# Edge MLP of a graph network: edge attributes stacked on 128 partitions, two parts of h as one stationary operand, register values masked

## The chip, the cores and the metric

One core of one Trainium2 chip runs the whole program. The metric is the device time of one execution in microseconds (us), median of several. Engines are named as in the profile: PE (TensorE matmul), PEld (its weight loads), DVE (VectorE), ACT (ScalarE), POOL (GpSimd), SP (SyncE). A name with a q behind it (PEldq, POOLq) is that engine's sequencer, which runs register, branch and wait instructions.

## The reference

Four graph layers, each with a residual and a layer norm, over 6250 nodes with 64 features and 200000 edges sorted by destination. The change lies in the second layer, the edge MLP, and in helpers that all layers use.

```python
def _L1_gnn_ref(x, edge_index, edge_attr, u, batch, W1, b1, W2, b2):
    src, dst = edge_index
    edge_input = jnp.concatenate([x[src], x[dst], edge_attr, u[batch[src]]], axis=-1)
    h = jax.nn.relu(edge_input @ W1 + b1)
    agg = jax.ops.segment_sum(h, dst, num_segments=x.shape[0])
    new_input = jnp.concatenate([x, agg, u[batch]], axis=1)
    return jax.nn.relu(new_input @ W2 + b2)

x = _layernorm(x + _L0_gnn_ref(x, src, dst, L0_gnn_W, L0_gnn_b))         # 3 sums over the graph
x = _layernorm(x + _L1_gnn_ref(x, edge_index, edge_attr_64, ...))        # the edge MLP
x = _layernorm(x + _L2_gnn_ref(x, src, dst, edge_weight, L2_gnn_gamma))  # 2 weighted sums
x = _layernorm(x + _L3_gnn_ref(x, edge_index, ...))                      # 1 sum
```

## The kernel before, in words

The program runs in stages with a barrier between them. Two of them matter here.

**The build of the dense matrices** (150 to 2541 us of the span). Edges are turned into dense count and weight matrices, so that the other layers are plain matmuls. There are 1250 groups of 5 destination nodes; a group takes 1 or a larger odd number of "quads" of edge columns, 1808 quads in all. For each quad POOL (`take`, L569) subtracts the start keys, DVE makes the one-hots (`hots`, L816) and their weighted planes (`weights`, L823) into one of two slots, and PE multiplies (`pair`, 2 matmuls at L1496 and 12 at L1504); ACT copies a finished group out of its bank (L1266, L1267). DVE may be two quads ahead of PE (`SLOTS = 2`), POOL eight quads ahead of DVE (`QRING = 8`), PE four groups ahead of ACT (`TURN = 4`). How many quads a group has is known only at run time: each engine that needs it reads numbers from SBUF into registers. PE does that in `groups`, once for a turn of four groups (5 values by `bounds_of`, 312 turns and one last turn of two groups with 3 values). POOL does it once for a span of ten groups (11 values by `bounds_of`, 10 by `deltas_of`, 125 spans). ACT reads one value for each group with `load`. All go through the helpers `load` (the read shows as L338) and `loads` (L342).

**The edge MLP** (3430 to 6100 us of the span). 196 slabs of 1024 edges; `CHUNKS = 8` tiles of 128 edges each. POOL gathers the source part of z from the DRAM table, 8 indirect DMAs for a slab (`mlp_gathers`, L612) into one of `RING = 4` buffers. PE (`z_of`) adds up the destination part in a PSUM bank with 24 bf16 products (L1423 to L1425, one-hots as the stationary operand) and the edge attributes with 8 f32 products (L1428, which the trace shows as 16 matmul instructions): stationary is a 64x128 tile of `ea_sb`, moving is `W1c`, 64x64. DVE adds the gathered part (L892), makes the next slab's transposed one-hots (L872, for which PE's next `z_of` waits), and together with ACT (L1321, L1322: relu) splits h into three bf16 parts (L899, L903, L905). PE (`windows_of`, L1437) multiplies the parts with one-hots into a window of 128 nodes, 24 products for a slab: stationary `parts` 128x64, moving 128x128. DVE adds the window into ACC (L879) and writes the indices of the slab four further on (L908), for which POOL waits. SP loads the row of relative indices (L486) and the edge attributes (L494) for each slab. DVE and PE read the window positions into registers with `loads` once for four slabs.

Of the kernel before, what the change touches and what calls it, by code (L numbers as in the profile page):

```python
# [6 lines left out]
P = 128  # L7
CHUNKS = 8
SLAB = CHUNKS * P
RING = 4  # L10
# [44 lines left out]
MOST = P // 16 * 14  # L55
EPS_LN, EPS_H = 1e-5, 1e-7
# [38 lines left out]
def gnn_kernel(nc, xT, src, dst, weight, eaT, consts, counts, small, mats, wide, gamma_h, out):  # L95
# [9 lines left out]
    with ctx:  # L105
# [37 lines left out]
        parts = WORK[:, 2048:3584].bitcast(BF16).rearrange("p (s k n) -> p s k n", s=2, k=3)  # L143
        ea_sb = WORK[0:D, 3584:5632].rearrange("p (s n) -> p s n", s=2)
# [77 lines left out]
        W1c, W1d, W2b, W2c = (mat[0:D, i * D:(i + 1) * D] for i in (6, 7, 9, 10))  # L222
# [114 lines left out]
        def load(eng, of, low, high):  # L337
            return nc.s_assert_within(eng.value_load(of), low, high, skip_runtime_bounds_check_because="it was worked out within them")  # L338
# [50 lines left out]
        def _(sp):  # L389
# [139 lines left out]
        def _(pool):  # L529
# [7 lines left out]
            pool.wait_ge(tails_cleared, 1)  # L537
            pool.wait_ge(edges_step, at_setup(0, "slab_max"))
# [96 lines left out]
        def _(dve):  # L635
# [230 lines left out]
            def mlp_pass(R):  # L866
# [7 lines left out]
                with dve.Fori(0, R) as r:  # L874
                    def add_window(i, u, pos):
                        n = slab_no(RB, r, i, u)
                        dve.wait_ge(windows_ready, n + 1)
                        dve.wait_ge(slabs_free, n + RING)
                        V.tensor_tensor(ACC[:, ds(pos, P)], ACC[:, ds(pos, P)], banks[0:D, u % 2, 0:P], ALU.add).then_inc(slabs_free, 1)  # L879
# [6 lines left out]
                    def turn(i, first, goes_on=True):  # L886
                        at = loads(dve, pos_i[0:1, 0:RING] if first == 0 else pos_i[0:1, ds(i * RING + (first - 1), RING + 1)], 0, DUMP)
                        for u in range(first, first + RING):
# [10 lines left out]
                            V.tensor_tensor(g_sb[:, w, :], g_sb[:, w, :], parts[:, v, 0, :], ALU.subtract).then_inc(parts_step, 1)  # L899
# [3 lines left out]
                            V.tensor_copy(parts[:, v, 1, :], g_sb[:, w, :]).then_inc(parts_step, 1)  # L903
                            dve.wait_ge(parts_step, m * 2 + 2)
                            V.tensor_tensor(parts[:, v, 2, :], g_sb[:, w, :], parts[:, v, 1, :], ALU.subtract).then_inc(parts_ready, 1)  # L905
# [330 lines left out]
        def _(act):  # L1236
# [53 lines left out]

            did("pqr1", C.activation(pqr[:, 0:2 * D], mat[:, 4 * D:6 * D], ACT.Copy))
# [25 lines left out]
            with act.Fori(0, R) as r:  # L1317
                with act.Fori(0, TURNS) as i:
                    for u in range(RING):
                        act.wait_ge(zsum_ready, r * SLABS + i * RING + (u + 1 + 2))  # L1320
                        C.activation(parts[:, u % 2, 0, :], g_sb[:, u, :], ACT.Relu)  # L1321
                        C.activation(g_sb[:, u, :], g_sb[:, u, :], ACT.Relu).then_inc(h_ready, 1)  # L1322
# [64 lines left out]
        def _(pe):  # L1387
# [25 lines left out]
            def mlp_pass(R):  # L1413
# [3 lines left out]
                def z_of(r, i, u, pos):  # L1417
# [8 lines left out]
                    pe.wait_ge(ea_loaded[v], (r * (SLABS // 2) + i * (RING // 2) + (u // 2 + 1)) * 16)  # L1426
                    for c in range(CHUNKS):
                        last = T.matmul(banks[:, 2 + v, c * D:(c + 1) * D], ea_sb[:, v, c * P:(c + 1) * P], W1c, start=False, stop=c == CHUNKS - 1, skip_group_check=True)  # L1428
                    last.then_inc(z_ready, 1)

                def windows_of(r, i, u):
# [3 lines left out]
                    for c in range(CHUNKS):  # L1435
                        for k in range(3):
                            last = T.matmul(banks[0:D, v, 0:P], parts[:, v, k, c * D:(c + 1) * D], hots[:, v, c // 2, :, c % 2],  # L1437
                                            start=c == 0 and k == 0, stop=c == CHUNKS - 1 and k == 2, skip_group_check=True)
# [207 lines left out]
            for g, (first, past) in enumerate(EIGHT):  # L1646
                for t in range(first, past):
                    last = T.matmul(banks[0:LO, g, (t - first) * D:(t - first + 1) * D], ACC[:, t * LO:(t + 1) * LO], W2b, start=True, stop=True, skip_group_check=True)
                did(f"ln1 product{g}", last)
# [92 lines left out]
```

## Time and profile before

| what | value |
|---|---|
| time, median of 3 runs | 6733.62 us (6725.39 to 6737.43) |
| profiled execution, span from first to last instruction | 7388.9 us |
| own time of the profiled execution | not listed; only its span is |
| mean granted PE clock | 0.802 |
| build stage in the profile | 2391 us |
| edge MLP stage in the profile | 2669 us |

The profiled execution is 655.3 us longer than the median of the timed runs. Times of rows are those of the profiled execution; the time to be forecast is that of the timed runs.

### The profile page before, as it was taken

How to read it: one execution, taken by the hardware profiler on the slowest of the kernel's cores; microseconds unless marked ns; L12 is line 12 of the kernel's file. 1: busy time of each engine (PE TensorE's matmuls, PEld its weight loads, DVE VectorE, ACT ScalarE, POOL GpSimd, SP SyncE). 2: the span in 40 equal slices, each digit the busy share in tenths (PEclk: the TensorE clock that was granted, in tenths of full speed). 3: DMA queues.
4: the chain of work that ended last, by engine and by line, in shares of the span. 5: the costliest groups of instructions: out<-in, count | busy, mean ns of one | idle time of the engine just before them, and what ended most of it. 6: DMA issues, size and time to landing. Idle time of an engine off the chain costs nothing.

```text
span 7388.9 us, 160613 instructions
## 1 busy us (share of the span) xinstructions
PE 5124.8 (69%) x52214; PEld 4234.4 (57%) x52215; DVE 3236.4 (44%) x5886; ACT 1321.7 (18%) x3390; POOL 2130.6 (29%) x3521
## 2 busy tenths in 40 slices
PE   1999988777777799892655565655565567747665
PEld 1777776666666699892555554554554553323265
DVE  7999888777777611213222222222222231030133
ACT  0122234455555400000000000000000000010010
POOL 1222222222222100002555555555555540000000
PEclk9999999999999989995555555555555558979977
DMA  1011223334343388875222222222222228969755
GB/s 33 24 51 55 79 75 103 131 122 137 123 140 126 117 327 350 341 283 97 60 59 56 60 59 57 59 59 56 59 59 56 60 55 330 418 249 418 319 232 210
DMA packets 427400, 1053.65 MB, mean 143 GB/s; under 512 B 126711, under 2 KB 283713, under 8 KB 398401
## 3 DMA queue, kind: packets, MB, share of 16 engines
q1 hardware_dynamic: 377090, 1000.81, 38.0%
q0 software_dynamic: 50176, 51.48, 3.3%
q14 instruction: 103, 0.84, 0.0%
q8 instruction: 31, 0.51, 0.0%
HBM read 809.69 MB, written 242.41 MB: 142 GB/s over the span
## 4 chain that ended last, share of the span: by engine, by line
PE 45%; another core or an unknown queue 17%; DVE 14%; DMA 8%; issue 7%; ACT 2%; POOLq 2%; ACTq 1%; SPq 1%; DVEq 1%; POOL 0%; PEldq 0%; PEld 0%
PE banks L1504 16%; PE banks L1465 11%; DMA T<-dense_w 8%; PE banks L1428 5%; PE banks L1496 4%; DVE T L816 3%; PE banks L1437 3%; DVE T L823 2%; PE banks L1535 2%; POOLq L342 1%; ACTq L338 1%; PE banks L1423 1%; DVE WORK L905 1%; DVE WORK L893 1%
## 5 line engine op out<-in xcount | busy, mean ns | idle before, releaser
L612 POOL DMA_INDIRECT WORK<-table,idx x1568 | 1498.6, 956 | 2015.5 <-DVE idx L911 872.8
L1504 PE MATMUL banks<-T 128*128 128x125 bf16 (+1 forms) x21696 | 1667.6, 226 | 42.0 <-DVE T L823 7.7
L1504 PEld LDWEIGHTS banks<-T 128*128 128x128 bf16 x21696 | 1441.7, 115 | 337.8 <-DVE T L823 323.8
L816 DVE TENSOR_TENSOR T<-T 128x750 bf16<-128x750 bf16 x1808 | 999.6, 553 | 390.4 <-PE banks L1504 313.1
L569 POOL TENSOR_TENSOR T<-T 128x12 f32 x1816 | 551.2, 304 | 1778.1 <-DVE T L823 1277.2
L823 DVE TENSOR_TENSOR T<-T 128x750 bf16<-128x750 bf16 x1808 | 1000.6, 553 | 62.1
L1496 PE MATMUL banks<-T 128*128 128x250 bf16 x3616 | 709.4, 277 | 362.8 <-DVE T L816 128.7
L1437 PE MATMUL banks<-WORK 128*64 128x128 bf16 x4704 | 633.1, 301 | 416.8 <-issue 410.1
L1465 PE MATMUL banks<-WORK,T 125*128 125x192 bf16 (+1 forms) x10000 | 834.7, 247 | 61.5 <-DVE WORK L955 61.5
L1465 PEld LDWEIGHTS banks<-WORK,T 125*128 125x128 bf16 (+1 forms) x10000 | 832.4, 99 | 63.7 <-issue 47.3
L1428 PE MATMUL banks<-mat,WORK 64*128 64x64 f32 x3136 | 684.6, 376 | 204.5 <-issue 203.0
L1437 PEld LDWEIGHTS banks<-WORK 128*64 128x64 bf16 x4704 | 488.1, 160 | 532.4 <-issue 511.4
L892 DVE TENSOR_TENSOR WORK<-banks,WORK 128x512 f32<-128x512 f32 x196 | 135.5, 691 | 1477.5 <-remote 1177.0
L1428 PEld LDWEIGHTS banks<-mat,WORK 64*128 64x128 f32 x3136 | 627.1, 286 | 246.4 <-issue 231.5
L1266 ACT ACTIVATE WORK<-banks 125x252 f32<-125x252 f32 x1250 | 477.6, 382 | 1473.4 <-PE banks L1504 1407.5
L1535 PE MATMUL banks<-T,WORK 125*64 125x391 f32 (+1 forms) x3200 | 575.7, 500 | 228.3 <-DMA T<-dense_w 187.0
L1423 PE MATMUL banks<-T,WORK 128*128 x1568 | 255.8, 232 | 508.9 <-DVE WORK L872 445.3
L1321 ACT ACTIVATE WORK<-WORK 128x512 bf16<-128x512 f32 x196 | 123.5, 630 | 2504.2 <-DVE WORK L892 2374.9
L1535 PEld LDWEIGHTS banks<-T,WORK 125*64 125x64 f32 x3200 | 253.4, 137 | 549.5 <-issue 433.7
L1496 PEld LDWEIGHTS banks<-T 128*128 128x128 bf16 x3616 | 277.6, 100 | 414.4 <-DVE T L816 262.1
L1423 PEld LDWEIGHTS banks<-T,WORK 128*128 128x128 bf16 x1568 | 188.4, 122 | 562.6 <-issue 561.9
L1080 DVE COPY ACC<-banks 128x1564 f32<-128x1564 f32 x2 | 3.6, 1786 | 764.0 <-PE banks L1535 764.0
(336 smaller groups left out, 3392.7 us busy)
## 6 DMA issues: line engine op xcount, KB each, us to landing
T<-dense_c SPq DMA_DIRECT2D x200, 1562.5 KB, 8.4
T<-dense_w SPq DMA_DIRECT2D x200, 782.0 KB, 10.3
T<-dense_w SPq DMA_DIRECT2D x200, 780.5 KB, 10.4
dense_w<-WORK SPq DMA_DIRECT2D x250, 546.9 KB
WORK<-rel_rows SPq DMA_DIRECT2D x197, 256.0 KB
WORK<-in_eaT SPq DMA_DIRECT2D x196, 256.0 KB
dense_c<-T SPq DMA_DIRECT2D x13, 3125.0 KB, 10.6
dense_c<-ACC SPq DMA_DIRECT2D x12, 3125.0 KB, 10.7
```

The lines of the kernel that those rows point to most:

```text
L569: nc.gpsimd.tensor_tensor(quads[:, ds(slot, 1), :, :].rearrange("p s k t -> p (s k) t"), lists[:, :, ds(col, QUAD)], starts[:, u, :].unsqu ...
L612: nc.gpsimd.indirect_dma_start(out=g_sb[:, u, c * D:(c + 1) * D], out_offset=None, in_=table, in_offset=bass.IndirectOffsetOnAxis(ap=idx[: ...
L816: V.tensor_tensor(planes[:, v, 0:HOTS].rearrange("p (k n t) -> p k n t", k=3, t=QUAD), iota2[:, 0:LO, :].unsqueeze(1).to_broadcast([P, 3, ...
L823: V.tensor_tensor(planes[:, v, PRODUCTS:PLANES].rearrange("p (k n t) -> p k n t", k=3, t=QUAD)[:, :, 0:LO, :], planes[:, v, 2 * LO * QUAD: ...
L1266: C.activation(dense_out[0:LO, b0, b, :], banks[0:LO, bank, KEYS:KEYS + 2 * WCOLS], ACT.Copy)
L1423: T.matmul(z, lhsT, QW12[:, ds(at * 2, D)], start=c == 0, stop=False, skip_group_check=True)
L1428: last = T.matmul(banks[:, 2 + v, c * D:(c + 1) * D], ea_sb[:, v, c * P:(c + 1) * P], W1c, start=False, stop=c == CHUNKS - 1, skip_group_c ...
L1437: last = T.matmul(banks[0:D, v, 0:P], parts[:, v, k, c * D:(c + 1) * D], hots[:, v, c // 2, :, c % 2], start=c == 0 and k == 0, stop=c == ...
L1465: last = T.matmul(banks[0:cols, 2 * u + s, 0:3 * D], a_rows[:, u, h * WAYS + s * LO:h * WAYS + s * LO + cols], x123[:, h, :], start=h == 0 ...
L1496: T.matmul(banks[:, u, 0:KEYS], lows[:, t, :], hot[:, t, 0:KEYS], start=begins and t == 0, stop=False, skip_group_check=True)
L1504: last = T.matmul(banks[:, u, to - low // QUAD:to + LO + high // QUAD], keys[:, t, j, :], planes[:, v, first - low:past + high].rearrange( ...
L1535: last = [T.matmul(banks[c * D:(c + 1) * D, 4 * h + j, 0:n], lt[:, y, :], aw_sb[0:LO, 4 * y + 2 * h + c, j * PIECE:j * PIECE + n], start=f ...
```

## The change

The edge MLP is rearranged, and values read into registers are masked.

- Edge attributes: chunks 0 to 3 of a slab lie on partitions 0 to 63, chunks 4 to 7 on partitions 64 to 127, brought by two DMAs instead of one. `W1c` becomes a 128x128 block diagonal of its own. One product now makes z of two chunks: 4 f32 products for a slab instead of 8, moving side 128 columns instead of 64.
- The three parts of h lie side by side for each chunk. The first two are one stationary operand of 128 columns, so one product gives two sums on 128 partitions; the third stays alone: 16 products for a slab instead of 24. ACC gets all 128 partitions, both halves are summed when ACC is multiplied by `W2b`, which is now taken on 128 partitions.
- `load` and `loads` mask each value read (unless values may be negative) with 22 ones.
- One-time: a memset of W1c on POOL, two copies on ACT.

```diff
         def load(eng, of, low, high):
-            return nc.s_assert_within(eng.value_load(of), low, high, ...)
+            return nc.s_assert_within(eng.snap(eng.value_load(of) & MASK), low, high, ...)
         def loads(eng, of, low, high):
             _, values = nc.values_load_multi_w_load_instructions(of, engines=[eng.engine], min_val=low, max_val=high,
-            return values
+            if low < 0:
+                return values
+            return [nc.s_assert_within(eng.snap(v & MASK), low, high, ...) for v in values]
-                        sp.dma_start(ea_sb[:, u % 2, :], eaT[ds(i * RING + u, 1), :, :].rearrange("a f e -> f (a e)"))\
-                          .then_inc(ea_loaded[u % 2], 16)
+                        for h in range(2):
+                            sp.dma_start(ea_sb[h * D:(h + 1) * D, u % 2, :], eaT[ds(i * RING + u, 1), :, h * HALF_SLAB:(h + 1) * HALF_SLAB].rearrange("a f e -> f (a e)"))\
+                              .then_inc(ea_loaded[u % 2], 16)
+            nc.gpsimd.memset(W1c[:], 0.0)
-                V.memset(ACC[:], 0.0).then_inc(round_set, 1)
+                V.memset(ACC_full[:], 0.0).then_inc(round_set, 1)
-                        V.tensor_tensor(ACC[:, ds(pos, P)], ACC[:, ds(pos, P)], banks[0:D, u % 2, 0:P], ALU.add)
+                        V.tensor_tensor(ACC_full[:, ds(pos, P)], ACC_full[:, ds(pos, P)], banks[:, u % 2, 0:P], ALU.add)
-                            V.tensor_copy(parts[:, v, 1, :], g_sb[:, w, :]).then_inc(parts_step, 1)
+                            V.tensor_copy(parts[:, v, :, D:2 * D], h).then_inc(parts_step, 1)
+            for h in range(2):
+                side = slice(h * D, (h + 1) * D)
+                C.activation(W1c[side, side], mat[side, 6 * D:7 * D], ACT.Copy)
-                    for c in range(CHUNKS):
-                        last = T.matmul(banks[:, 2 + v, c * D:(c + 1) * D], ea_sb[:, v, c * P:(c + 1) * P], W1c, start=False, stop=c == CHUNKS - 1, ...)
+                    for c in range(CHUNKS // 2):
+                        last = T.matmul(banks[:, 2 + v, :].rearrange("p (h c f) -> p c h f", h=2, f=D)[:, c, :, :], ea_sb[:, v, c * P:(c + 1) * P], W1c[:], ...)
                     for c in range(CHUNKS):
-                        for k in range(3):
-                            last = T.matmul(banks[0:D, v, 0:P], parts[:, v, k, c * D:(c + 1) * D], hots[:, v, c // 2, :, c % 2], ...)
+                        T.matmul(banks[:, v, 0:P], parts[:, v, c, 0:2 * D], hots[:, v, c // 2, :, c % 2], ...)
+                        last = T.matmul(banks[0:D, v, 0:P], parts[:, v, c, 2 * D:3 * D], hots[:, v, c // 2, :, c % 2], ...)
```

## Rows read from the trace of the kernel before

**Rows 1.** The page: span, and busy time of each engine.

```profile
span 7388.9 us, 160613 instructions
PE 5124.8 (69%) x52214; PEld 4234.4 (57%) x52215; DVE 3236.4 (44%) x5886; ACT 1321.7 (18%) x3390; POOL 2130.6 (29%) x3521
```

**Rows 2.** Windows of the build stage and the edge MLP stage.

```profile
core 0: us, PE busy (x) PEld busy (x) DVE busy (x) ACT busy (x) POOL busy (x), PEclk, DMA share, GB/s
150.00:2541.00 2391.00, 1986.77 (x25312) 1639.43 (x25312) 1936.84 (x3616) 976.07 (x2750) 609.66 (x1941) 0.99 0.30 98
3430.80:6099.90 2669.10, 1571.74 (x12544) 1363.97 (x12544) 751.89 (x1567) 225.37 (x392) 1498.56 (x1568) 0.56 0.23 59
```

**Rows 3.** Waits in the edge MLP stage: who waited for whom, us, times, longest.

```profile
DVE WORK L892 <- remote: 1143.5, 79, 18.7
POOL WORK L612 <- DVE idx L908: 660.8, 136, 9.5
DVE WORK L892 <- PE banks L1428: 280.7, 109, 3.3
SPq L486 <- DVE WORK L872: 1768.1, 120, 22.0
```

**Rows 4.** Line L612, the gathers: durations ns min/median/max, first and last start.

```profile
L612 POOL DMA_INDIRECT WORK<-table,idx x1568: 938/944/1448, 3430.8 to 6071.1; - x196
```

**Rows 5.** Timeline of slab 0: its z products, the last two gathers, DVE.

```profile
3444.37 3.67 PE L1428 MATMUL banks<-mat,WORK 64*128 64x64 f32 x16
...
3468.68 0.94 POOL L612 DMA_INDIRECT WORK<-table,idx  x1 [0.30 <-issue]
3469.92 0.94 POOL L612 DMA_INDIRECT WORK<-table,idx  x1 [0.30 <-issue]
...
3475.59 0.69 DVE L892 TENSOR_TENSOR WORK<-banks,WORK 128x512 f32<-128x512 f32 x1 [33.55 <-remote]
```

**Rows 6.** Timeline of two slabs in the middle of the edge MLP.

```profile
4489.36 2.77 PE L1437 MATMUL banks<-WORK 128*64 128x128 bf16 x24
...
4493.76 3.67 PE L1428 MATMUL banks<-mat,WORK 64*128 64x64 f32 x16
...
4508.30 0.94 POOL L612 DMA_INDIRECT WORK<-table,idx  x1 [0.30 <-issue]
4511.31 0.69 DVE L892 TENSOR_TENSOR WORK<-banks,WORK 128x512 f32<-128x512 f32 x1 [16.81 <-remote]
...
4518.47 0.69 DVE L892 TENSOR_TENSOR WORK<-banks,WORK 128x512 f32<-128x512 f32 x1 [2.98 <-PE banks L1428]
```

**Rows 7.** PE's groups in the edge MLP: busy us, mean ns, idle before.

```profile
L1428 PE MATMUL banks<-mat,WORK 64*128 64x64 f32 x3102 | 678.5, 376 | 204.5 <-issue 203.0
L1437 PE MATMUL banks<-WORK 128*64 128x128 bf16 x4656 | 628.8, 301 | 414.3 <-issue 410.1
L1437 PEld LDWEIGHTS banks<-WORK 128*64 128x64 bf16 x4656 | 484.2, 160 | 529.7 <-issue 508.7
```

**Rows 8.** Register loads by line, and one register operation of PE.

```profile
L342 PEldq TENSOR_LOAD <-WORK x313: 578/585/2118, 152.1 to 2536.2; - x157
L342 POOLq TENSOR_LOAD <-WORK x250: 1021/2268/10431, 152.1 to 2518.9; - x125
L338 ACTq TENSOR_LOAD <-WORK x1250: 271/282/1499, 152.0 to 2538.5; - x179
L342 DVEq TENSOR_LOAD <-pos_i x50: 319/1184/1204, 3441.6 to 6095.1; - x50
L1513 PEldq ALU_OP  x1248: 36/36/42, 153.3 to 2534.9; - x179
```

**Rows 9.** One turn of PE at 2206 us: lines L342, L1513, L1491, then timeline.

```profile
L342 PEldq TENSOR_LOAD <-WORK x1: 588/588/588, 2206.3 to 2206.3; - x1
L1513 PEldq ALU_OP  x1: 36/36/36, 2206.9 to 2206.9; - x1
L1491 PEldq ALU_OP  x1: 32/32/32, 2207.0 to 2207.0; - x1
...
2207.14 0.40 PE L1496 MATMUL banks<-T 128*128 128x250 bf16 x2 [0.81 <-DVE T L816]
2208.38 0.55 DVE L816 TENSOR_TENSOR T<-T 128x750 bf16<-128x750 bf16 x1 [0.82 <-PE banks L1504]
```

**Rows 10.** A long load on POOL, and DVE waiting behind it.

```profile
L342 POOLq TENSOR_LOAD <-WORK x2: 3488/6278/9067, 1607.0 to 1616.2; - x2
...
1620.75 0.55 DVE L816 TENSOR_TENSOR T<-T 128x750 bf16<-128x750 bf16 x1 [3.13 <-POOL T L569]
```

**Rows 11.** Waits in the build stage.

```profile
DVE T L816 <- PE banks L1504: 313.1, 292, 2.8
DVE T L816 <- POOL T L569: 65.2, 48, 14.5
```

More of the change, by code:

```diff
@@ L9 @@
 SLAB = CHUNKS * P
+HALF_SLAB = SLAB // 2
 RING = 4
@@ L55 @@
 MOST = P // 16 * 14
+MASK = (1 << 22) - 1
 EPS_LN, EPS_H = 1e-5, 1e-7
@@ L221, in gnn_kernel @@
         mat = sb("mat", [P, 12 * D])
-        W1c, W1d, W2b, W2c = (mat[0:D, i * D:(i + 1) * D] for i in (6, 7, 9, 10))
+        W1d, W2c = (mat[0:D, i * D:(i + 1) * D] for i in (7, 10))
+        W2b = mat[:, 9 * D:10 * D]
+        W1c = sb("W1c", [P, P])
         W01, W23, WL3 = mat[:, 0:D], mat[:, 2 * D:3 * D], mat[:, 11 * D:12 * D]
@@ L337, in load @@
         def load(eng, of, low, high):
-            return nc.s_assert_within(eng.value_load(of), low, high, skip_runtime_bounds_check_because="it was worked out within them")
+            return nc.s_assert_within(eng.snap(eng.value_load(of) & MASK), low, high, skip_runtime_bounds_check_because="it was worked out within them")
         def loads(eng, of, low, high):
@@ L343, in loads @@
                                                                  skip_runtime_bounds_check_because="they were worked out within them")
-            return values
+            if low < 0:
+                return values
+            return [nc.s_assert_within(eng.snap(v & MASK), low, high, skip_runtime_bounds_check_because="they were worked out within them") for v in values]
         def bounds_of(eng, g, n):
@@ L878, in add_window @@
                         dve.wait_ge(slabs_free, n + RING)
-                        V.tensor_tensor(ACC[:, ds(pos, P)], ACC[:, ds(pos, P)], banks[0:D, u % 2, 0:P], ALU.add).then_inc(slabs_free, 1)
+                        V.tensor_tensor(ACC_full[:, ds(pos, P)], ACC_full[:, ds(pos, P)], banks[:, u % 2, 0:P], ALU.add).then_inc(slabs_free, 1)
                     dve.wait_ge(round_set, (RB + r) * 2 + (PB * 3 + 3))
@@ L898, in turn @@
                             dve.wait_ge(h_ready, m + 1)
-                            V.tensor_tensor(g_sb[:, w, :], g_sb[:, w, :], parts[:, v, 0, :], ALU.subtract).then_inc(parts_step, 1)
+                            h = g_sb[:, w, :].rearrange("p (c f) -> p c f", f=D)
+                            V.tensor_tensor(h, h, parts[:, v, :, 0:D], ALU.subtract).then_inc(parts_step, 1)
                             if u:
@@ L1320, in _ @@
                         act.wait_ge(zsum_ready, r * SLABS + i * RING + (u + 1 + 2))
-                        C.activation(parts[:, u % 2, 0, :], g_sb[:, u, :], ACT.Relu)
+                        C.activation(parts[:, u % 2, :, 0:D], g_sb[:, u, :].rearrange("p (c f) -> p c f", f=D), ACT.Relu)
                         C.activation(g_sb[:, u, :], g_sb[:, u, :], ACT.Relu).then_inc(h_ready, 1)
@@ L1425, in z_of @@
                         T.matmul(z, lhsT, QW3[:, ds(at, D)], start=False, stop=False, skip_group_check=True)
-                    pe.wait_ge(ea_loaded[v], (r * (SLABS // 2) + i * (RING // 2) + (u // 2 + 1)) * 16)
-                    for c in range(CHUNKS):
-                        last = T.matmul(banks[:, 2 + v, c * D:(c + 1) * D], ea_sb[:, v, c * P:(c + 1) * P], W1c, start=False, stop=c == CHUNKS - 1, skip_group_check=True)
+                    pe.wait_ge(ea_loaded[v], (r * (SLABS // 2) + i * (RING // 2) + (u // 2 + 1)) * 32)
+                    for c in range(CHUNKS // 2):
+                        last = T.matmul(banks[:, 2 + v, :].rearrange("p (h c f) -> p c h f", h=2, f=D)[:, c, :, :], ea_sb[:, v, c * P:(c + 1) * P], W1c[:],
+                                        start=False, stop=c == CHUNKS // 2 - 1, skip_group_check=True)
                     last.then_inc(z_ready, 1)
@@ L1435, in windows_of @@
                     for c in range(CHUNKS):
-                        for k in range(3):
-                            last = T.matmul(banks[0:D, v, 0:P], parts[:, v, k, c * D:(c + 1) * D], hots[:, v, c // 2, :, c % 2],
-                                            start=c == 0 and k == 0, stop=c == CHUNKS - 1 and k == 2, skip_group_check=True)
+                        T.matmul(banks[:, v, 0:P], parts[:, v, c, 0:2 * D], hots[:, v, c // 2, :, c % 2],
+                                 start=c == 0, stop=False, skip_group_check=True)
+                        last = T.matmul(banks[0:D, v, 0:P], parts[:, v, c, 2 * D:3 * D], hots[:, v, c // 2, :, c % 2],
+                                        start=False, stop=c == CHUNKS - 1, skip_group_check=True)
                     last.then_inc(windows_ready, 1)
@@ L1647, in _ @@
                 for t in range(first, past):
-                    last = T.matmul(banks[0:LO, g, (t - first) * D:(t - first + 1) * D], ACC[:, t * LO:(t + 1) * LO], W2b, start=True, stop=True, skip_group_check=True)
+                    last = T.matmul(banks[0:LO, g, (t - first) * D:(t - first + 1) * D], ACC_full[:, t * LO:(t + 1) * LO], W2b, start=True, stop=True, skip_group_check=True)
                 did(f"ln1 product{g}", last)
```

6 lines of the change are left out of this document (3 added, 3 removed).

## The prediction

> **What bounds the kernel now.** I read the page first, then the windows of the stages, then waits and timelines inside the two stages that the change touches. PE is busy 69% of the span [rows 1], but a share of the whole says little here, since the stages have different limits.
>
> *Edge MLP.* In its 2669 us PE is busy 1572, POOL 1499, DVE 752 [rows 2]: nobody is full. The longest wait is DVE's at L892 for something that the profile can't name (1143 us, 79 times), and POOL itself waits 661 us for the indices that DVE writes late [rows 3]. The reader is to look at slab 0. Its z products start at 3444.4 and are shown for 3.67 us, yet DVE starts the sum at 3475.6, 4.7 us after POOL's thirty-second gather in a row has ended (3469.92 + 0.94) [rows 5]. In the middle it is the same: products at 4493.8, DVE at 4511.3, 2 us after the end of a run of gathers; and the next slab, with POOL quiet, follows 7.16 us later (4518.47 − 4511.31) behind an ordinary wait for PE [rows 6]. Nothing in the program makes slab 0 wait for the gathers of slab 3. So in the profiled execution the stage is held by a disturbance while gathers run, and I take it for one of the recording: the profiled span is 655.3 us longer than the median (7388.9 − 6733.6) [rows 1], and I can work out how long the stage would be without it. A gather holds POOL 0.944 us and the next follows after 0.30 [rows 4, 6]: 1568 × 1.25 = 1960 us. Add what the last slab needs after its gathers, some 15 us (2 for landing, 7.2 for its sums, the rest its window products and the last addition): 1975 us. The profile has 2669, which is 694 more. That is the 655 us within 40. Hence: in the timed runs the edge MLP runs at POOL's pace, 10.0 us for a slab (10.2 if I divide 2669 − 655 by 196), while the loop through DVE and PE needs 7.16. It has 2.8 us to spare.
>
> By itself: the Trainium skill's page "NOTIFIC — the notification-queue block", section "3. Interfaces", says that the block which writes trace records can hold back the engines that produce them. No row here shows that mechanism, and nothing below needs it.
>
> *Build.* In 2391 us PE is busy 1987 and DVE 1937 [rows 2]; they hand over two slots to each other. Once in a turn of four groups PE reads five values: the load starts at 2206.3, takes 0.588, then two register operations, and the next matmul starts at 2207.14 after 0.81 us of idle PE [rows 9]. The row names DVE's L816 as releaser, but DVE had filled both slots long before: after the gap it is DVE that waits, 0.82 us at 2208.38 [rows 9]. Over the stage it waits 313 us for PE, 292 times, about once per turn [rows 11]. So the register load of a turn is on the path, fully: both engines stand still for it, and nothing recovers it later.
>
> **The change part by part.**
>
> 1. *Edge attribute products.* 16 f32 matmul instructions become 8 (mean 376 ns each now, pipelined to 3.67 / 16 = 0.23 us [rows 5, 7]); the moving side doubles. Bounds: between nothing (if each takes twice as long) and 8 × 0.23 = 1.8 us a slab.
> 2. *Window products.* 24 pairs become 16; now 24 take 2.77 us, 0.115 each [rows 6]; mean of one 301 ns, since they overlap [rows 7]. Saves up to 0.9 us a slab. Parts 1 and 2 shorten a loop of at most 7.16 us below POOL's 10.0; POOL's 8 gathers and their waits are untouched. Worth 0; the cover is POOL's pace. Without it they would be worth up to 2.7 × 196 = 530 us. Only behind the last gather do they show, once: −3 us. A gain from the 40 us that my sum leaves unexplained is possible.
> 3. *DVE and ACT* do the same element counts in strided form (L903, L905, L1321), and L879 and the memset of ACC on 128 instead of 64 partitions with the same columns: 0 on the path; under the 2.8 us of slack anything up to 2.8 a slab is hidden.
> 4. *DMAs.* SP issues one more a slab; SP waits 1768 us for DVE [rows 3]. What is queued behind it is the next slab's relT load, needed a slab later. 0.
> 5. *Register masks in the edge MLP.* 5 on DVE and 4 on PE for four slabs, behind a load of 1.18 us on DVE [rows 8]: +0.5 us in 40. Hidden by the same slack. 0.
> 6. *One-time work*: two small copies on ACT, a memset on POOL: +1 us at most.
> 7. *Register masks in the build*, which is where I expect the time. On PE 312 × 5 + 3 = 1563 masks, all between the load and the first matmul of a turn. What one costs the trace doesn't show directly. Own record of such an operation: 0.036 us [rows 8]; that is the lower bound. But between the end of the load (2206.3 + 0.588 = 2206.89) and the matmul at 2207.14 lie 0.25 us, in which the sequencer does two of them [rows 9]. Half of that, 0.125, is the upper bound for one; shared over two operations and the issue of the matmul it is 0.083. L1513 and L1491 start 0.1 apart by the rows, rounded. I take 0.10. So a turn grows by 0.5 us, and 1563 × 0.10 = **+156 us**. By 0.036 it would be 56, by 0.125 it would be 195; if a mask turned out as two operations, 313.
>
>    The gap between 0.036 and 0.10 has a rule: by the Trainium skill, "Perfetto Trace Analysis", section "Sequencer-only Instruction (DRAIN, etc)", the profiler reports only the execution of such an instruction, not its fetch and decode. The trace agrees: 0.068 us of records in a stretch of 0.25. By the record alone the sum would be 56, by the stretch 125 to 195.
>
>    DVE is late next? No: with a gap of 1.3 instead of 0.8 us it stands 1.3 instead of 0.8.
> 8. *Masks on POOL*: 11 a span, +1.1 us behind loads of 2.3 us each (median) and up to 10.4 [rows 8]. POOL is eight quads (10 us) ahead, so this is hidden, except behind the long loads, where DVE waits 3.13 us [rows 10], 65 us in all at 48 places [rows 11]. Some ten places × 1.1 = +11. In the same places POOL's lateness covers PE's longer gap in two or three turns, −1.2 each, −12. Together 0.
> 9. *Masks on ACT*: one for a group, +0.1 us. ACT is busy 976 of 2391 us [rows 2] and has four banks. 0.
>
> Sum: +156 − 3 + 1 = **+154 us**. On the profiled span the build stage goes from 2391 to about 2545 us. In the timed runs 6733.6 + 154 = **6888 us** (+2.3%). The sum is made in the profiled execution's build stage, and by the reckoning above (694 against 655) that stage is not stretched there.
>
> **The rivals.**
>
> - *Masks at their own record*, 0.036 us each: +56 − 2, 6788 us. For: the record. Against: the 0.25 us stretch.
> - *Faster: the edge MLP is not at POOL's pace.* If the waits of rows 5 and 6 are real work that also holds the timed runs, or if POOL gathers faster unrecorded, then parts 1 and 2 shorten the loop, up to 2.7 us a slab, of which the z part (1.8) lies in the loop from L892 to L892: −353 us, and with the masks 6733.6 − 353 + 156 = 6537 us. It decides from 0.8 us a slab (156 / 196). For: POOL does wait for DVE in the profile (661 us [rows 3]). Against: the sum of POOL's pace explains the 655 us almost to the point, and slab 0 waits without cause.
> - *Nothing*: PE's longer gap is taken up because DVE was the limit, or the masks run under the wait for a bank; 6733 us. Against: DVE waits 0.82 us behind the gap.
> - *Masks cost double* (two register operations each, or POOL's and ACT's masks reach the path too): +313 − 2, 7045 us. For: no such mask stands in this trace, so that it could come as two. Against: it is one operation on one value and a constant.
>
> **How the numbers follow.** My forecast (masks 0.083 to 0.125 us each, MLP hidden): 0.50, own range 6860 to 6930. Masks at their record: 0.17. Double: 0.12. Faster: 0.14. Nothing: 0.07. Slower by over 0.2% (13 us, about what a measurement of this kernel tells from no change): 0.50 + 0.17 + 0.12 = 0.79; faster 0.14; same 0.07. The range reaches from just above "nothing" over the cheap masks and the forecast into the dear ones: 6745 to 6975, which leaves out the faster case, the unchanged one and the far part of the double one, 0.2 to 0.25 together.
>
> **What would show it.** In the profile after: the build stage some 155 us longer at equal PE and DVE busy time; PE's gap at a turn 1.3 us instead of 0.81, DVE's wait behind it as long; five register operations after each load of PE, 0.1 us apart; 8 f32 and 16 bf16 matmuls a slab; POOL's gathers 1.25 us apart as before. The profiled edge MLP may change by any amount without the timed runs following. I am wrong if the build stage keeps its 2391 us, or if the timed runs fall, which would mean that the loop through PE held the edge MLP.

## The result, and the profile after

The changed kernel takes 6791.6 us, median of 4 runs (6781.61 to 6795.14), against 6733.78 (6725.39 to 6737.43) for the kernel before on the same chip: ratio 1.0091, 95% interval 1.0077 to 1.0105, which is +57.8 us. The prediction was 6888 us, range 6745 to 6975. It is slower, as forecast, but by 58 us instead of 154.

The page of the changed kernel, to be read against [rows 1]:

```profile
span 6793.4 us, 161658 instructions
PE 4884.1 (72%) x49078; PEld 3840.0 (57%) x49079; DVE 3222.3 (47%) x5886; ACT 1317.9 (19%) x3392; POOL 2154.0 (32%) x3522
```

The first thing to see is the span. The profiled execution of before ran 655 us over the median of its kernel [rows 1]; this one has a span of 6793.4 us inside a run of 6795.14 us, so it is an undisturbed one. What disturbed the other stays open. Its windows of the two stages the change touches (columns as in [rows 2]):

```profile
core 0: us, PE busy (x) PEld busy (x) DVE busy (x) ACT busy (x) POOL busy (x), PEclk, DMA share, GB/s
3510.30:5502.40 1992.10, 1304.50 (x9408) 943.93 (x9408) 742.71 (x1567) 225.39 (x392) 1501.91 (x1568) 0.58 0.34 78
150.00:2600.00 2450.00, 1994.89 (x25251) 1647.01 (x25252) 1928.00 (x3609) 967.24 (x2738) 627.13 (x1934) 0.98 0.30 95
```

The edge MLP has 3136 matmuls fewer (9408 against 12544), as the diff says, and lasts 1992 us; the 2669 us of [rows 2] are not a gain, as the run with the old edge MLP shows below. What paces it is in the gathers' row (columns as in [rows 4]):

```profile
L620 POOL DMA_INDIRECT WORK<-table,idx x1568: 940/945/1296, 3510.3 to 5488.7; - x196
```

Waits from 3560 to 5480 us (us in total, times, longest):

```profile
DVE WORK L900 <- DMA WORK<-table,idx: 1123.6, 190, 6.6
...
POOL WORK L620 <- issue: 453.7, 1489, 0.3
...
POOL WORK L620 <- DVE idx L917: 10.1, 33, 0.3
```

All 190 slabs of that window have DVE waiting for a gather to land, and none for PE; POOL issues one gather after another (0.3 us between them, 1489 times) and waits for DVE's indices 10 us in all, where [rows 3] had 661. The same in a timeline of one slab:

```profile
4399.73 0.69 DVE L900 TENSOR_TENSOR WORK<-banks,WORK 128x512 f32<-128x512 f32 x1 [5.85 <-DMA WORK<-table,idx]
...
4403.16 2.05 PE L1440 MATMUL banks<-W1c,WORK 128*128 128x128 f32 x8
...
4405.25 0.32 PE L1451 MATMUL banks<-WORK 128*64 128x128 bf16 x1
...
4408.51 0.32 PE L1451 MATMUL banks<-WORK 128*64 128x128 bf16 x1
4409.67 0.69 DVE L900 TENSOR_TENSOR WORK<-banks,WORK 128x512 f32<-128x512 f32 x1 [5.75 <-DMA WORK<-table,idx]
```

z is complete at 4405.21 (4403.16 + 2.05), and DVE adds it at 4409.67: 4.5 us of slack. This slab takes 9.94 us (4409.67 − 4399.73), the 196 of them 10.1 us in the mean (from the first to the last start of a gather 1978 us).

**Where the 58 us are.** The load of `rounds_i` on SP is the first thing behind the build. Before:

```profile
L338 SPq TENSOR_LOAD <-rounds_i x1: 481/481/481, 2552.0 to 2552.0; - x1
```

After (line 338 is now line 342):

```profile
L342 SPq TENSOR_LOAD <-rounds_i x1: 477/477/477, 2618.6 to 2618.6; - x1
```

So the build ends 66.6 us later. A second execution of the changed kernel ends it at 2611.9, 59.9 us later. Of the stage from there to the edge MLP, the part from 2677.2 to 3510.3 takes 833 us against 821 before (2609.9 to 3430.8). A second execution of the changed kernel takes 821 too, and in the other traces the stretch lasts from 820 to 845, so its 12 us belong to no part of the change. Behind the edge MLP the two differ by 2 us (1291 and 1289).

Inside the build, one turn of PE, to be read against [rows 9]. The operations of PE's sequencer at the lines of the compare for more quads (L1529), the load (L346), the wait of the group (L1527) and the first wait of `pair` (L1505):

```profile
L1529 PEldq ALU_OP  x2: 36/36/36, 2209.9 to 2210.0; - x2
L1529 PEldq COMPARE_BRANCH  x1: 208/208/208, 2210.1 to 2210.1; - x1
...
L346 PEldq TENSOR_LOAD <-WORK x1: 581/581/581, 2210.8 to 2210.8; - x1
...
L1527 PEldq ALU_OP  x1: 36/36/36, 2211.5 to 2211.5; - x1
L1505 PEldq ALU_OP  x2: 36/36/36, 2211.6 to 2211.7; - x2
```

The timeline of the same turn:

```profile
2209.84 0.92 PE L1518 MATMUL banks<-T 128*128 128x125 bf16 x12
...
2211.78 0.40 PE L1510 MATMUL banks<-T 128*128 128x250 bf16 x2 [1.02 <-ACT ACC L1276]
...
2213.02 0.55 DVE L824 TENSOR_TENSOR T<-T 128x750 bf16<-128x750 bf16 x1 [1.02 <-PE banks L1518]
```

Behind the load stand three register operations, where [rows 9] has two: one mask, not five. The other masks are somewhere else, and a count over the build tells where. Before:

```profile
L1515 PEldq ALU_OP  x1250: 32/32/32, 164.1 to 2538.1; - x179
...
L1491 PEldq ALU_OP  x1529: 32/32/36, 153.4 to 2537.8; - x192
```

After, the same two lines under their new numbers:

```profile
L1529 PEldq ALU_OP  x2500: 36/36/36, 165.4 to 2604.8; - x193
...
L1505 PEldq ALU_OP  x1842: 32/32/36, 154.3 to 2604.6; - x185
```

1250 more at L1529 and 313 more at L1505 are the 1563 masks that the prediction counted. But 1250 of them stand where the value is first used: the upper bound of a group is masked just before the compare `past > begin + 1`, behind the group's first fourteen matmuls. Only the first value of a turn is masked between load and matmul. PE's idle time at a turn grew from 0.86 to 1.03 us (medians over the 311 to 313 turns, worked out from the starts in the trace), by 0.17 and not 0.5. From the start of the last matmul ahead of a load to the start of the first one behind it, with the load's own time taken off, the median grew from 0.46 to 0.66 us, which is two steps of 0.1.

A median is not yet a sum, so here is the sum over the build, added up from the starts and ends in the two traces. The stretch around the load, without the load, grew by 51 us (151 to 202). PE is busy 13 us longer (1987 to 2000). The loads themselves came out 30 us shorter (274 to 244), and PE's idle time away from the turns 31 us longer (49 to 81), of which 26 are waits of over 0.3 us for a late DVE. These last two cancel; each is one execution, and the one before is the disturbed one. The kernel with the masks alone and the changed kernel again give the same stretch, 202 and 203 us.

### The profile page after: what moved, and what is told of

The parts are those of the page before. It is cut to its first block, busy times and chain, and to the rows that moved or that the text cites. A ratio compares the mean times of both kernels' runs of the same rounds, so it can differ in the third digit from the quotient of the medians.

```text
span 6793.4 us, 161658 instructions
## 1 busy us (share of the span) xinstructions
PE 4884.1 (72%) x49078; PEld 3840.0 (57%) x49079; DVE 3222.3 (47%) x5886; ACT 1317.9 (19%) x3392; POOL 2154.0 (32%) x3522
## 4 chain that ended last, share of the span: by engine, by line
PE 32%; POOL 20%; DVE 13%; issue 13%; DMA 10%; POOLq 7%; ACT 2%; ACTq 1%; SPq 1%; DVEq 0%; PEldq 0%; PEld 0%
POOL WORK L620 19%; PE banks L1518 13%; PE banks L1479 12%; DMA T<-dense_w 8%; POOLq L346 4%; PE banks L1510 3%; DVE T L824 3%; DVE T L831 2%; PE banks L1549 2%; DMA WORK<-table,idx 1%; POOLq L577 1%; ACTq L342 1%; POOLq L586 1%; POOL T L577 1%; SPq L488 0%
## 5 line engine op out<-in xcount | busy, mean ns | idle before, releaser
L577 POOL TENSOR_TENSOR T<-T 128x12 f32 x1816 | 570.6, 314 | 1818.4 <-DVE T L831 1212.7
L1435 PE MATMUL banks<-T,WORK 128*128 x1568 | 280.2, 240 | 746.2 <-DVE WORK L880 746.2
L1451 PE MATMUL banks<-WORK 128*64 128x128 bf16 x1568 | 451.5, 288 | 0.0
L1449 PE MATMUL banks<-WORK 128*128 128x128 bf16 x1568 | 422.6, 270 | 7.3 <-DVE WORK L914 7.3
L1440 PE MATMUL banks<-W1c,WORK 128*128 128x128 f32 x1568 | 400.6, 437 | 0.0
L1440 PEld LDWEIGHTS banks<-W1c,WORK 128*128 128x128 f32 x1568 | 354.2, 331 | 0.0
```

The costliest lines, as they stand in the source:

```text
L577: nc.gpsimd.tensor_tensor(quads[:, ds(slot, 1), :, :].rearrange("p s k t -> p (s k) t"), lists[:, :, ds(col, QUAD)], starts[:, u, :].unsqu ...
L1435: T.matmul(z, lhsT, QW12[:, ds(at * 2, D)], start=c == 0, stop=False, skip_group_check=True)
L1440: last = T.matmul(banks[:, 2 + v, :].rearrange("p (h c f) -> p c h f", h=2, f=D)[:, c, :, :], ea_sb[:, v, c * P:(c + 1) * P], W1c[:], star ...
L1451: last = T.matmul(banks[0:D, v, 0:P], parts[:, v, c, 2 * D:3 * D], hots[:, v, c // 2, :, c % 2], start=False, stop=c == CHUNKS - 1, skip_g ...
```

## Experiments

In each, the ratio is to the kernel before on the same chip. "Over the changed kernel" is worked out as the difference of two ratios times the time before, unless both ran on one chip.

**1. The masks alone.** The kernel before with nothing but

```diff
+MASK = (1 << 22) - 1
-            return nc.s_assert_within(eng.value_load(of), low, high, ...)
+            return nc.s_assert_within(eng.snap(eng.value_load(of) & MASK), low, high, ...)
...
-            return values
+            if low < 0:
+                return values
+            return [nc.s_assert_within(eng.snap(v & MASK), low, high, ...) for v in values]
```

> The kernel before with only the masks in load and loads; its edge MLP is the old one. Theory (the masks cost 0.1 us each where they lie on PE's path, about two of five in a turn, and the edge MLP is hidden behind POOL's gathers): slower than before by 60 to 80 us, 6795 to 6815 us, and the changed kernel at most 20 us faster than this one. Rival (masks cost more, some 150 us as predicted, and the rearranged edge MLP gives about 95 us back): 6880 to 6890 us. Rival (masks cost nothing and the rearranged edge MLP costs 58 us): 6734 us.

Measured: 6805.46 us against 6749.58, ratio 1.0088 (1.0072 to 1.0104). The changed kernel has 1.0091 (1.0077 to 1.0105). The masks are the whole loss; everything else in the diff is worth nothing that these runs can tell, which is some 14 us either way by the two intervals. And its profile shows the old edge MLP undisturbed (span 6803.4 us). The gathers:

```profile
L615 POOL DMA_INDIRECT WORK<-table,idx x1568: 940/944/1427, 3493.2 to 5498.6; - x196
```

Its waits from 3550 to 5400 us:

```profile
DVE WORK L895 <- DMA WORK<-table,idx: 1096.3, 181, 6.4
...
POOL WORK L615 <- DVE idx L911: 28.9, 95, 0.3
```

Its gathers span 2005 us, those of the changed kernel 1978 (on another chip, where a gather was 0.958 us in the mean instead of 0.975). Of the same chip as the masks alone there is a kernel with the new edge MLP, that of experiment 3 with every value masked twice, and its gathers span 2007 us, so the two forms last equally long where they can be compared. DVE waits for a gather in each of the window's 181 slabs. So the 2669 us of [rows 2] with their waits for "remote" were a disturbance of that one execution, and both edge MLPs run at POOL's pace.

**2. Four more masks behind the load.** This tests the price in a known place directly, beside the changed kernel again on the same chip.

```diff
                     bounds = bounds_of(pe, g0, n)
+                    for k in range(1, 5):
+                        bounds[0] = pe.snap(bounds[0] & ((MASK + 1 << k) - 1))
```

> The changed kernel with four more masks of PE's first value of each turn, so that they stand all between the load and the first matmul of the turn: 313 turns x 4 = 1252 more register operations there, and nothing else changed. My theory (each such operation costs its 0.10 us step when it stands in that stretch, and costs nothing when it stands where PE's queue still has work): +0.10 x 1252 = +125 us over the changed kernel, so about 1.028 times the kernel before, and PE's median gap at a turn from 1.03 to about 1.43 us. Rival (each costs its own record of 0.036 us wherever it stands, and the +58 of the change is 1563 times that): +45 us over the changed kernel, 1.016 times the kernel before, gap 1.17 us.

> The changed kernel as it is, on the same chip as the run with four more masks behind the load, for the difference between the two. Both theories: 1.009 times the kernel before, as it was measured first.

Measured: 6915.15 us, ratio 1.0275 (1.0258 to 1.0292), and 6782.86 us for the changed kernel, 1.0084 (1.0067 to 1.01). The difference, 132.3 us, over 313 × 4 = 1252 operations is 0.106 us each. The record of such an operation is still 0.032 to 0.036; one turn of the kernel with four more, by lines and then in the timeline:

```profile
L346 PEldq TENSOR_LOAD <-WORK x1: 580/580/580, 2214.2 to 2214.2; - x1
...
L1505 PEldq ALU_OP  x6: 32/32/36, 2214.9 to 2215.4; - x6
...
2215.51 0.40 PE L1510 MATMUL banks<-T 128*128 128x250 bf16 x2 [1.42 <-ACT T L1276]
...
2216.76 0.55 DVE L824 TENSOR_TENSOR T<-T 128x750 bf16<-128x750 bf16 x1 [1.42 <-PE banks L1518]
```

Six operations take from 2214.9 to 2215.4, 0.1 us apart; PE's idle time at a turn is 1.42 us and DVE's behind it the same. The median gap is 1.43 us, as my theory had it and not the rival's 1.17. From the end of the load to the next matmul the median is 0.247 us before, 0.347 after and 0.718 here: one step for one mask, and four more for four. Added up over the turns, the stretch around the load without the load is 324 us here and 203 in the changed kernel again, 121 of the 132 us.

In a sentence by itself: the Trainium skill, "Perfetto Trace Analysis", section "Sequencer-only Instruction (DRAIN, etc)", says that the profiler's record of such an instruction leaves out its fetch and decode; the runs agree, 0.036 us of record in 0.093 to 0.106 us of time.

**3. Every value masked twice; only PE's masked twice.** Both from the changed kernel:

```diff
+MASK2 = (1 << 23) - 1
# every engine
-            return nc.s_assert_within(eng.snap(eng.value_load(of) & MASK), low, high, ...)
+            return nc.s_assert_within(eng.snap(eng.snap(eng.value_load(of) & MASK) & MASK2), low, high, ...)
...
-            return [nc.s_assert_within(eng.snap(v & MASK), low, high, ...) for v in values]
+            return [nc.s_assert_within(eng.snap(eng.snap(v & MASK) & MASK2), low, high, ...) for v in values]
# PE only
+            if eng.engine == nc.tensor.engine:
+                values = [eng.snap(v & MASK2) for v in values]
```

> The changed kernel with each value masked twice (the second mask has 23 ones, so that it stays an operation of its own), on every engine. Theory (0.1 us a mask on PE's path, two of five on it): the build stage 60 to 70 us longer than in the changed kernel, 6850 to 6860 us. Rival (the first mask alone costs something, or the cost lies elsewhere): no more than 10 us slower, 6792 to 6802 us. Rival (all five on the path): +156 us, 6948 us.

> As masks_twice, but only PE's values from loads are masked a second time; POOL, ACT and DVE have one mask. Theory (PE's masks carry the cost): equal to masks_twice within 10 us. Rival (POOL's eleven masks a span or ACT's one a group carry half or more): at most 30 us above the changed kernel, 6822 us.

Measured: 6894.21 us, 1.0208 (1.0195 to 1.0221), and 6868.55 us, 1.0175 (1.0162 to 1.0188). A second layer on PE alone costs (1.0175 − 1.0091) × 6749.6 = 57 us. It again puts two more steps on a turn: the distance from the last matmul's start to the load goes from 0.31 to 0.40 us, that from the load's end to the next matmul from 0.35 to 0.44 (medians). A second layer on every engine costs 79 us, so that the other engines' masks are worth 22, give or take some 12 by the intervals. Both expectations missed here: I had 60 to 70 us for every engine, and no more than 10 between the two kernels. DVE's waits in the build (150 to 2540 us) show them. With every value masked twice:

```profile
DVE T L825 <- PE banks L1519: 343.3, 319, 3.5
...
DVE T L825 <- POOL T L578: 127.1, 105, 14.9
```

With PE's alone:

```profile
DVE T L827 <- PE banks L1521: 380.4, 302, 3.7
...
DVE T L827 <- POOL T L580: 79.7, 57, 14.6
```

105 places against 57. With one layer this wait is 108.2 us at 57 places after, 96.7 at 54 with the masks alone, and 65.2 at 48 before [rows 11]. That it is POOL's masks which do it is read off this wait; no kernel has POOL's masks alone. Nor has one the first layer on PE alone. The first layer on all engines costs no more than the second on PE alone (58 and 57), so whether the other engines' first masks cost anything is open.

**4. Longer turns.** If a turn costs what its load and masks cost, half as many turns should give back much. From the changed kernel; `n` is 8, 24, or 12 (the last one also has the window products in the order of experiment 6):

```diff
-                        pair(pe.snap(begin + (1 + QRING)), v, u, True)
+                        pair(pe.snap(begin + (1 + QRING)), v, u % TURN, True)
...
-                with pe.Fori(0, GROUPS // TURN) as i:
-                    groups(i * TURN, TURN)
-                groups(GROUPS // TURN * TURN, GROUPS % TURN)
+                with pe.Fori(0, GROUPS // n) as i:
+                    groups(i * n, n)
+                groups(GROUPS // n * n, GROUPS % n)
```

> The changed kernel, PE's loop in the build over turns of eight groups instead of four: one register load of nine values instead of two of five; banks and slots as before. Theory (each turn's load with its loop branch leaves PE and DVE standing for about 1.0 us, and a load of nine values takes about 0.3 us more than one of five): 156 gaps fewer, each of the others some 0.3 us longer, so 156 x (1.03 - 0.30) = 110 us faster than the changed kernel, about 6680 us, which is faster than the kernel before too. Rival (the gap is covered by DVE's own pace): no change, 6792 us.

> The changed kernel with turns of 12 groups in the build and the grouped order of window products. Turns of 24 lost 318 us with 598 instruction packets instead of 30 and waits of 12 us for nothing that the trace names. Theory (a loop body of 24 groups no longer stays near PE and is fetched each time, one of 12 still stays): some 20 to 30 us faster than turns of 8, ratio 0.995 to 0.998 to the kernel before, instruction packets near 32. Rival (the body of 12 is already fetched again in each turn): slower than the changed kernel, several hundred packets. The order of the window products changes nothing here, since POOL's gathers set the pace.

> The changed kernel with PE's loop in the build over turns of 24 groups: 52 register loads of 25 values. Turns of 8 gained 55 us of the 110 expected, with more time at the lower PE clock. Theory (the gaps are the limit, each load of 25 values stands 2 to 3 us): 52 x 3 = 150 us of gaps against 234 in turns of 8, another 30 to 50 us faster, 0.4 to 0.8% below the kernel before. Rival (PE without its pauses is clocked down and gives it back): within 15 us of turns of 8, ratio 0.998 to 1.002 to the kernel before.

Measured: turns of 8 give 6757.84 us, 1.001 (1.0001 to 1.0018); turns of 12 give 6734.6, 1.0014 (1.0005 to 1.0024); turns of 24 give 7109.47, 1.0566 (1.0548 to 1.0584). Turns of 8 give back 55 us of the 58, half of what I had expected. PE's gaps at the turns shrink by 128 us in all (361 to 233, added up from the traces). Two things took the rest back. One is in the windows of the late build. After:

```profile
1660.00:2100.00 440.00, 325.39 (x4172) 273.71 (x4172) 317.21 (x598) 229.38 (x652) 117.42 (x327) 0.99 0.40 128
2100.00:2520.00 420.00, 314.75 (x3976) 266.84 (x3976) 300.54 (x566) 219.89 (x625) 109.88 (x312) 0.97 0.38 123
```

With turns of 8:

```profile
1660.00:2100.00 440.00, 346.08 (x4207) 285.34 (x4204) 323.07 (x603) 231.55 (x663) 112.38 (x329) 0.95 0.40 129
2100.00:2520.00 420.00, 332.24 (x4019) 274.47 (x4020) 306.90 (x573) 219.89 (x630) 106.56 (x314) 0.93 0.41 132
```

PE is busy 20 us longer in a window for about the same matmuls (346 and 4207 against 325 and 4172), because the granted clock is lower, 0.95 and 0.93 instead of 0.99 and 0.97. Over the whole build PE is busy 44 us longer (2000 to 2044). The other is that DVE is late more often: its wait for POOL in the build goes from 108.2 us to 135.7, and PE's idle time away from the turns grows by 25 (81 to 106). Together they are 69 of the 128 us. With turns of 12 the first window has 0.90, DVE's wait for POOL is 157.5 us, and nothing more is gained, where I had expected 20 to 30 us. With turns of 24 something else comes up. The page's row of the queue that fetches instructions, after:

```profile
q8 instruction: 30, 0.49, 0.0%
```

With turns of 24:

```profile
q8 instruction: 598, 9.80, 0.6%
```

And PE's wait in the same kernel (150 to 2540 us):

```profile
PE banks L1510 <- issue: 391.2, 100, 12.0
```

The body of the loop is fetched again and again (598 packets, 9.8 MB), and PE stands 391 us at 100 places for nothing that the profile names, once for 12 us. Its gap at a turn is 7.5 us in the median instead of 1.03, most of it ahead of the load, and instruction packets fall into it (two into the one from 319.8 to 325.0 us, at 320.3 and 323.3). With turns of 12 there are 33 packets. The masks of a turn are one more thing in a body that has such an end to its length.

**5. Half of the gathers.** What are the new products worth when POOL's pace doesn't cover them? Gathers of four of the eight chunks are left out in each slab (so z lacks its source part there), in the old edge MLP (with the masks) and in the new one:

```diff
-                            for c in range(CHUNKS):
+                            for c in range(CHUNKS // 2):
                                 nc.gpsimd.indirect_dma_start(
...
+                V.memset(WORK[:, 5632:7680], 0.0)
...
-                            dve.wait_ge(gathered[w], (...) * (16 * CHUNKS))
+                            dve.wait_ge(gathered[w], (...) * (8 * CHUNKS))
```

> masks_only (the old edge MLP) with only 4 of the 8 gathers of a slab: the source part of z of chunks 4 to 7 is left out (their buffer is cleared once at the start). POOL's pace is then 5 us a slab. Theory (POOL's pace hides a loop through PE and DVE of about 7.2 us a slab in the old edge MLP): 196 x (10.2 - 7.2) = 590 us faster than masks_only, about 6215 us. Rival (the edge MLP was held by something else than POOL's pace): no more than 100 us faster.

> The changed kernel with the same 4 gathers of 8 left out. Theory (the rearranged products shorten the loop by the 1.6 us that the edge attribute products are shorter, to about 5.6 us a slab): 300 us faster than half_gathers_old, about 5910 us. Rival (the new products save nothing on the loop): equal to half_gathers_old within 30 us.

Measured: old 5934.12 us, 0.8813 (0.8794 to 0.8832); new 6020.24, 0.8933 (0.8916 to 0.8951). That both fall by 770 us and more shows again that POOL held the stage. The old form fell 281 us lower than the 6215 I had expected: its slab takes 5.8 us (gathers from 3498.7 to 4631.2), so its loop is shorter than the 7.16 us that I took from [rows 6]. And I had expected the new form to be the faster one, by 300 us, and it is 86 us slower, 0.44 us a slab. The timeline of one slab in the old form:

```profile
4004.63 2.00 PE L1432 MATMUL banks<-mat,WORK 64*128 64x64 f32 x16
4006.55 1.56 PE L1441 MATMUL banks<-WORK 128*64 128x128 bf16 x24
```

In the new form (first pair and last product of 16):

```profile
4003.56 0.22 PE L1450 MATMUL banks<-WORK 128*128 128x128 bf16 x1
...
4003.71 0.24 PE L1452 MATMUL banks<-WORK 128*64 128x128 bf16 x1
...
4006.07 0.24 PE L1452 MATMUL banks<-WORK 128*64 128x128 bf16 x1
```

24 products of 64 stationary columns take 1.56 us, 0.065 each. The 16 new ones, of 128 and of 64 columns in turn, take 2.75 us (4006.07 + 0.24 − 4003.56), 0.34 a pair. Both stretches are at the full clock. At half of it the same 16 products take 3.8 us and 0.47 a pair, which is the slab of the changed kernel shown under the result. The windows of the two stretches, of the new form here and of the changed kernel there:

```profile
4003.50:4006.30 2.80, 2.80 (x21) 1.63 (x20) 2.32 (x4) 1.15 (x2) 2.15 (x3) 1.00 0.07 12
```

```profile
4405.00:4408.80 3.80, 3.80 (x17) 1.75 (x15) 0.00 (x0) 0.00 (x0) 2.89 (x4) 0.50 0.20 44
```

PEclk is 1.00 in the one (2.4 GHz) and 0.50 in the other (1.2 GHz); the old products of [rows 6] stand at 0.50 as well. PE has become the bound. A thousand us of the old form:

```profile
3600.00:4600.00 1000.00, 909.66 (x11041) 853.79 (x11041) 663.41 (x1382) 199.00 (x346) 677.16 (x691) 0.82 0.47 113
```

And of the new:

```profile
3600.00:4600.00 1000.00, 974.00 (x7520) 691.78 (x7517) 611.05 (x1254) 180.66 (x314) 643.28 (x627) 0.62 0.42 103
```

PE is busy 974 of 1000 us with 7520 matmuls against 11041, at a granted clock of 0.62 instead of 0.82. The execution with this profile is the slowest of five (6087.95 us, the others 5999.8 to 6043.59, at a somewhat higher clock), so its window shows the new form a little worse than it is in the median. Of its slabs, 53 have their window products at the full clock like the one shown, and 134 at half of it.

**6. The new products, grouped by width**, in the new form with half of the gathers:

```diff
                     for c in range(CHUNKS):
                         T.matmul(banks[:, v, 0:P], parts[:, v, c, 0:2 * D], ...)
+                    for c in range(CHUNKS):
                         last = T.matmul(banks[0:D, v, 0:P], parts[:, v, c, 2 * D:3 * D], ...)
```

> half_gathers_new with the window products in another order: first the eight with 128 stationary columns, then the eight with 64, instead of in turn. In half_gathers_new the 16 products in turn took 2.7 us at the higher clock, the old 24 of 64 columns 1.56 us. Theory (it is the change between a 128-column and a 64-column stationary operand, product after product, that costs): the 16 take some 1.2 us, the stage comes at least 1 us a slab down, 200 us faster than half_gathers_new, about 5820 us, and below half_gathers_old. Rival (the 128-column stationary operand itself or the f32 products cost, whatever the order): within 40 us of half_gathers_new, 6020 us. Rival (PE's clock falls and gives it back): products short, clock lower, time between the two.

Measured: 5828.77 us, 0.8672 (0.8654 to 0.8689), 95 us faster than the old form and 175 faster than the new one as written ((0.8813 − 0.8672) and (0.8933 − 0.8672) times 6723.8). One slab in its timeline:

```profile
3998.76 1.14 PE L1441 MATMUL banks<-W1c,WORK 128*128 128x128 f32 x8
3999.84 0.63 PE L1450 MATMUL banks<-WORK 128*128 128x128 bf16 x8
...
4000.40 0.64 PE L1453 MATMUL banks<-WORK 128*64 128x128 bf16 x8
```

Nine hundred us of it:

```profile
3600.00:4500.00 900.00, 625.06 (x8217) 557.86 (x8217) 648.90 (x1369) 196.67 (x342) 691.37 (x685) 0.87 0.48 125
```

The same 16 products take 1.2 us (4000.40 + 0.64 − 3999.84), PE is busy 69% of the window, and the granted clock is 0.87. In the kernel with all gathers this order is worth nothing, since POOL covers it: on this chip the gathers span 1978 us in the kernel with turns of 12 and this order, and 1980 in the changed kernel again. No kernel with all of its gathers is faster than the one before.

## Why the prediction was right in its direction and wrong in its size

- **The disturbed profile** (first part): right. The 655 us were no work of the kernel; the stage lasts 1992 us where I had worked out 1975, a slab 10.1 us in the mean where I had 10.0, and DVE waits for gathers alone. The loop of 7.16 us that I set against it was too long, since with half of the gathers a slab takes 5.8; there was more to spare than my 2.8 us.
- **Parts 1 and 2, worth 0 behind POOL's pace**: right, by masks alone (1.0088) against the whole change (1.0091). The price without cover was wrong. For the z products I had 0 to 1.8 us a slab, and they save 1.6 at 1.2 GHz (3.67 [rows 5] against 2.05) and 0.9 at 2.4 (2.00 against 1.14). For the window products I had a saving of up to 0.9, from the number of instructions; they cost 1.0 to 1.2 more (2.77 [rows 6] against some 3.8 at 1.2 GHz, 1.56 against 2.75 at 2.4). The rows of before have no products of two widths in turn, so this was an operation that the trace doesn't show, and I gave it no bound below nothing.
- **Parts 3 to 6, 0 or 1 us**: nothing in the runs speaks against it; they were not taken apart.
- **Part 7, the step that failed: "1563 masks, all between the load and the first matmul of a turn".** The count was right (1250 + 313), and so was the price, 0.10 us (0.106 in experiment 2; 0.036 refuted). The place was wrong. One of five stands behind the load. The one of the turn's last group stands ahead of the load (the two operations at 2209.9 and 2210.0) and also lies on the path: the load now starts 0.31 us after the last matmul's start instead of 0.21 (medians). The other three run while PE's queue has work, and cost nothing that the turns show. 313 × 2 × 0.1 = 63 us stands against the 58 that were measured; by the timed difference, 57.8 / (313 × 0.106) = 1.7 of five are on the path, and added up from the traces the stretch around the loads grew by 51 us. The term was 156 and should have been 63. A slip without consequence: "by the stretch 125 to 195" should begin at 130 (1563 × 0.083).
- **DVE is not late next** (end of part 7): right. DVE stands as long as PE does, 1.02 and 1.02 us at 2212, 1.42 and 1.42 with four more.
- **Part 8, POOL's masks together 0**: it fits the first layer, where PE waits 26 us longer for a late DVE and its loads are 30 us shorter in sum, but no run separates POOL's first masks from the rest. For a second layer it is too low: the other engines' masks cost 22 us, seen in DVE's wait for POOL.
- **Rivals.** "Masks at their own record" came out at 6788 us, 4 us from the measured time, and is wrong all the same: 1563 × 0.036 and 626 × 0.1 happen to be nearly the same sum. The price of four masks known to stand behind the load separates them, 132 us against 45. "Faster" is out (z is complete 4.5 us before DVE can use it), "nothing" is out, "double" is out.

## What to carry to other kernels

A register operation that a helper attaches to a loaded value appears where the value is first used: before pricing it, ask of each use what the engine's queue still holds at that point, and count only those in front of which it is empty. When a sum by a wrong mechanism comes out at the measured time, put several of the disputed operations in one known place and read the price there. And a smaller number of matmuls is no saving by itself: alternating two widths of the stationary operand cost more than the products it removed, until they were grouped.

## What the runs showed of the hardware that was not expected

- Products of 128 and of 64 stationary columns in turn run at 0.34 us a pair at 2.4 GHz and at 0.47 at 1.2; grouped by width, two of them take 0.15 at 2.4 GHz (1.2 / 8), and two of 64 columns alone 0.13 (1.56 / 12). Why a change of width costs is open. The Trainium skill, "TensorE: Matmul & The Clock Gate", section "Weight-path perf modes — Fast Weight Load (FWL) and DoubleRow", says that weights of 128 columns that aren't fp32 are loaded in another mode than others; that would fit a change of mode at each product, but no run here shows that this is the cause.
- In the build, shorter gaps at the turns came with a lower granted clock (0.99, 0.95, 0.90 in the same window for turns of 4, 8 and 12 groups). With turns of 8 PE's longer busy time took back 44 of the 128 us that the gaps gave, and longer waits for DVE another 25.
- The time of a load into PE's registers grows with the number of values and with what other engines load meanwhile: five values 0.585 us in the median and up to 2.3, nine values 0.847 and up to 3.2. In the changed kernel the 64 loads that fall beside no other engine's load take 0.58 to 0.59 us; every longer one overlaps such a load. With nine values:

```profile
L346 PEldq TENSOR_LOAD <-WORK x157: 792/847/3162, 152.7 to 2543.1; - x157
```
